# Ranks of the expert dispatch moved ahead of the last chunk's values, and destinations ahead of the logits' copy

## The chip, the core and the metric

One core of a Trainium2 chip runs the whole program. The time is device microseconds of one execution; three timed runs of the kernel before gave 2087.83 to 2091.14 us, median 2089.78. One further execution was profiled. The engines are named by their work: TensorE (matmul and transposes), VectorE, ScalarE, GpSimd (also issues the indirect DMAs) and SyncE (issues the other DMAs).

## What is computed

32 images of 224 x 224 x 3 are turned into 14 x 14 patch tokens each, 77 text tokens are put behind them (273 tokens of 192 values per sequence), and each sequence goes through an attention block with decay and a mixture of 8 experts, of which each token uses 2:

```python
h = tok(x, W, b)                                  # shifted patches, one matrix product
h = concatenate([h, txt], axis=1)                 # 32 x 273 x 192
h = h + attn(layernorm(h), ...)                   # linear attention with decay, then a gated MLP
h = h + ffn(layernorm(h), router_w, w1, b1, w2, b2)

# ffn, for each token:
probs = softmax(flat @ router_w.T)                # 8 logits
top_w, top_i = top_k(probs, 2); top_w /= top_w.sum(-1)
for e in range(8):
    w_e = sum(top_w * (top_i == e))
    out += w_e * (gelu(flat @ w1[e] + b1[e]) @ w2[e] + b2[e])
```

## The kernel before

There are three stages, one after the other: `patches` (tokens to HBM), `sequences` (the attention block, and the dispatch of each token's row to its two experts' buffers in HBM) and `experts` (53 tasks of 384 rows of one expert). The change is in `sequences`.

A sequence has 273 tokens, cut in 3 chunks of 91 (`NCH`, `CH`). Five parts of the work, of five successive sequences, run in one period: the front half `f` (norm, latent, q/k and value products), the attention `a` (scores, masks, values, sums), the back half `b` (projection, second norm, hidden layer), the tail `t` (final norm, transposes of the rows, logits of the router, the two best experts and their one-hot) and `o` (ranks, destinations, scatter of the rows). There are 36 periods; the first four and the last six are written out, and 26 run in a loop of two periods a pass. The order of the work of each engine is the order of the code in its `period` function (VectorE has `period_begin` and `period_end`); engines meet by semaphores only. On VectorE the loop branches back between `period_begin` of one period and `period_end` of the next, that is right ahead of `places`. The periods after the last front half are called the draining periods here: the first of them still has scores, the next has `b`, `t` and `o`, the next `t` and `o`, the last `o` alone.

The steps that the change touches:
- `ranks` (L1372, TensorE) multiplies the one-hot of the picked experts with a matrix of ones under the diagonal and a matrix of ones. The result says how many tokens ahead in the chunk, and how many in it, go to each expert. It is written to a PSUM bank of 512 floats.
- `places` (L847, VectorE) reads it and adds the fill of the experts' buffers (`base`, which it carries on). Its first instruction is L851, its last (L854) raises `rk_read`.
- `destinations` (L856, VectorE) picks the ranks of each token's two experts (L857), reduces (L858), converts to integers (L859) and writes the two weights (L861, L862). The last raises `dest_done`, for which GpSimd's `scatter` (L1168) waits; its DMAs are L1176.
- `logits_in` (L822, VectorE) copies the router's logits of the next sequence out of PSUM (L824) and raises `lg_read`; `top` finds the best two (L830 to L840). ScalarE takes `top_done` in `Tail.top` (L1062), between `sums(2)` and the copy of the transposes.
- `x_t` (L1230, TensorE) transposes the front half's `x_n` into banks 2 and 3. It waits for `lg_read`, since the logits lie in bank 2, and for `rk_read`, since the ranks lie in bank 3. Before it, `ranks` waits for `fl_a`, since bank 3 also held the transposed rows.
- `residual` (L1163, GpSimd) adds `h_again` and `x1` (L1166), ahead of `scatter`.

The scores use banks 0, 1, 4 and 5 (`SC`); `norm2_t` transposes into banks 4 and 5, and the q/k products use 7, 4 and 5.

Of the kernel before, what the change touches and what calls it, by code (L numbers as in the profile page):

```python
# [10 lines left out]
CH = 91  # L11
NCH = L // CH
# [4 lines left out]
E, F = 8, 768  # L17
# [66 lines left out]
class Memory:  # L84
# [31 lines left out]
    def c(self, name, p=128):  # L116
        a, b = CONST_AT[name]
        return self.cst[0:p, a:b]
# [253 lines left out]
def sequences(nc, mem, I, out):  # L372
# [13 lines left out]
    with ExitStack() as ctx:  # L386
        mem.ctx = ctx
        sb, sem, X, Y, c = mem.sb, mem.sem, mem.X, mem.Y, mem.c
# [63 lines left out]
        st_mm, st_d, sc_mm, sc_d, pv_mm = sem("state_mm"), sem("state_masked"), sem("score_mm"), sem("score_masked"), sem("pv_mm")  # L452
# [7 lines left out]
        fl_t, fl_a, lg_mm, lg_read = sem("flat_transposed"), sem("flat_t_copied"), sem("logits_mm"), sem("logits_read")  # L460
        top_done, ew_tanh, oh_done, rk_mm, rk_read, dest_done = (sem("top_done"), sem("top_tanh"), sem("one_hot_done"), sem("rank_mm"),
                                                                sem("rank_read"), sem("dest_done"))
# [7 lines left out]
        bank = mem.ps  # L470
# [87 lines left out]
        def _(dve):  # L558
# [36 lines left out]
            for k in range(2):  # L595
                wb = qkw[:, k, :].unsqueeze(1).to_broadcast([CH, NCH, DH])
                s(V.tensor_tensor(COS[:, :, k, :], cosc, wb, ALU.mult))
                for half in range(2):
                    o = slice(half * 8, half * 8 + 8)
# [195 lines left out]
            class Tail:  # L795
# [50 lines left out]

                def places(self):  # L847
                    self.wait(rk_mm)
                    before = bank[3][0:CH, 0:NCH * E].rearrange("p (c e) -> p c e", c=NCH)
                    total = bank[3][0:CH, 32:32 + NCH * E].rearrange("p (c e) -> p c e", c=NCH)  # L850
                    self.place(V.tensor_tensor(base[:, 1, :], base[:, 0, :], total[:, 0, :], ALU.add))  # L851
                    self.place(V.tensor_tensor(base[:, 2, :], base[:, 1, :], total[:, 1, :], ALU.add))
                    self.place(V.tensor_tensor(rk[:, :, :], before, base[:, :, :], ALU.add))
                    V.tensor_tensor(base[:, 0, :], base[:, 2, :], total[:, 2, :], ALU.add).then_inc(rk_read, 1)  # L854
# [34 lines left out]
            def period_end(f_, a_, b_, t_, o_):  # L889
                f, a = f_ and Front(f_), a_ and Attention(a_)  # L890
                b, t, o = b_ and Back(b_), t_ and Tail(t_, Tail.NORM), o_ and Tail(o_)
                if o:
                    o.places()
                if t:
                    t.logits_in()
                if o:
                    o.destinations()
                if t:
                    t.top()
                if a:  # L900
                    a.sums(0, 2, 0)
                    a.sums(2, 1, 6).then_inc(att_done, 1)
                    a.end()
                if f:
                    f.head_norm(b)
                    f.features(0)
                    if b:
                        b.half_silu(2)
                    f.features(1)
                    if b:  # L910
                        b.hidden_of_half(2)
                    f.features(2)
                    if b:
                        b.half_silu(3)
                        b.hidden_of_half(3)
                    f.gate_argument()
                elif b:
                    for m in range(2):
                        b.hidden(m)
                    for m in range(2, 4):  # L920
                        b.half_silu(m)
                        b.hidden_of_half(m)
# [285 lines left out]
        def _(pe):  # L1208
            MM, TR = nc.tensor.matmul, nc.tensor.transpose
# [146 lines left out]
            class Tail:  # L1356
# [15 lines left out]
                def ranks(self):  # L1372
                    self.wait(oh_done)
                    src = ohs[:, :, :].rearrange("p c e -> p (c e)")
                    MM(bank[3][0:CH, 0:NCH * E], c("before", CH), src, start=True, stop=True)
                    MM(bank[3][0:CH, 32:32 + NCH * E], c("ones", CH), src, start=True, stop=True).then_inc(rk_mm, 1)

            def period(f_, a_, b_, t_, o_):
                f, a = f_ and Front(f_), a_ and Attention(a_)
# [21 lines left out]
                if t:  # L1401
                    if b:
                        b.wait(pr_d)
                    t.flat_t()
                if a:
                    a.values(2, [0])
                    a.sums_t(0)
                if o:
                    if t:
                        t.wait(fl_a)  # L1410
                    o.ranks()
                if t:
                    t.logits()
                if a:
# [1 line left out]
                if f:  # L1416
                    if t:
                        t.wait(lg_read)
                    if o:
                        o.wait(rk_read)  # L1420
                    f.x_t()
                if a:
                    a.values(2, [2])
# [1 line left out]
                if f:  # L1425
                    f.latent()
                if b:
                    b.norm2_t()
                if a:
                    a.sums_t(2)  # L1430
                if f:
                    f.qk(b)
                    if a:
                        a.wait(att_done)
                    f.rest()
# [288 lines left out]
```

## Time and profile before

| | us |
|---|---|
| three timed runs | 2089.78, 2091.14, 2087.83 |
| profiled execution | 2090.61 |
| its span, first to last instruction | 2088.5 |
| patches stage, about | 37 to 302 |
| sequences stage, about | 302 to 1437 |
| experts stage, about | 1438 to the end |

| engine | busy us | share of the span |
|---|---|---|
| TensorE matmul | 1906.6 | 91% |
| TensorE weight load | 1649.6 | 79% |
| VectorE | 1344.0 | 64% |
| ScalarE | 1156.4 | 55% |
| GpSimd | 761.4 | 36% |

The times of a stage are read in the timeline, which lists for each engine its instructions with their start, their duration and, in brackets, how long the engine was idle before and which instruction ended that. Matmuls are pipelined, so that one starts before the one ahead of it has ended; the start times count. Neighbours of one line are merged to one row with a count.

### The profile page before, as it was taken

How to read it: one execution, taken by the hardware profiler on the slowest of the kernel's cores; microseconds unless marked ns; L12 is line 12 of the kernel's file. 1: busy time of each engine (PE TensorE's matmuls, PEld its weight loads, DVE VectorE, ACT ScalarE, POOL GpSimd, SP SyncE). 2: the span in 40 equal slices, each digit the busy share in tenths (PEclk: the TensorE clock that was granted, in tenths of full speed). 3: DMA queues.
4: the chain of work that ended last, by engine and by line, in shares of the span. 5: the costliest groups of instructions: out<-in, count | busy, mean ns of one | idle time of the engine just before them, and what ended most of it. 6: DMA issues, size and time to landing. Idle time of an engine off the chain costs nothing. (4 is left out here: it accounts for less than half of the span.)

```text
span 2088.5 us, 46697 instructions
## 1 busy us (share of the span) xinstructions
PE 1906.6 (91%) x15392; PEld 1649.6 (79%) x15392; DVE 1344.0 (64%) x4451; ACT 1156.4 (55%) x2670; POOL 761.4 (36%) x702
## 2 busy tenths in 40 slices
PE   3899479999999999999999999972999999999997
PEld 3897267777777777777777777752999999999997
DVE  4222458988889898989898989842444444444442
ACT  2554346666666666666676766622545454454542
POOL 4100011343434343444444444431344443444444
PEclk9999759999999999999999999985999999999999
DMA  9862300111111111111111111115778878787884
GB/s 249 161 132 60 75 9 18 30 33 29 33 29 33 29 33 29 33 29 33 29 33 29 33 29 33 34 30 152 175 185 183 190 176 194 173 195 178 187 186 91
DMA packets 211702, 187.47 MB, mean 90 GB/s; under 512 B 52532, under 2 KB 192792, under 8 KB 211544
## 3 DMA queue, kind: packets, MB, share of 16 engines
q1 hardware_dynamic: 179480, 157.11, 28.3%
q0 software_dynamic: 32112, 29.23, 9.7%
q14 instruction: 81, 0.66, 0.1%
q8 instruction: 29, 0.48, 0.1%
HBM read 140.31 MB, written 48.09 MB: 90 GB/s over the span
## 5 line engine op out<-in xcount | busy, mean ns | idle before, releaser
L1633 POOL DMA_INDIRECT out<-task_out,task_ids x159 | 266.5, 1676 | 390.8 <-DVE task_out L1566 334.9
L1675 PE MATMUL psum<-task_w,task_hidden 128*128 128x192 f32 x1908 | 318.9, 326 | 0.5 <-DVE task_out L1564 0.5
L1675 PEld LDWEIGHTS psum<-task_w,task_hidden 128*128 128x128 f32 x1908 | 308.9, 190 | 0.8 <-issue 0.8
L1176 POOL DMA_INDIRECT dispatched<-rows,dest x192 | 220.0, 1146 | 106.7 <-issue 55.2
L1342 PE MATMUL psum<-back_t,w 96*128 96x273 f32 x1024 | 249.3, 396 | 2.5 <-ACT back_t L1039 2.5
L1342 PEld LDWEIGHTS psum<-back_t,w 96*128 96x128 f32 x1024 | 194.6, 191 | 52.3 <-ACT qk L995 7.9
L1592 ACT ACTIVATE task_w_hi<-task_w 128x768 fp32r<-128x768 f32 x106 | 83.8, 838 | 258.0 <-DMA task_b<-expert_b 258.0
L1602 ACT ACTIVATE task_hidden<-psum,task_b 128x384 f32<-128x384 f32 x318 | 182.2, 580 | 78.9 <-PE psum L1664 77.8
L1139 POOL TENSOR_TENSOR v_ext<-v,gate_tmp 91x576 f32<-91x576 f32 x32 | 37.3, 1165 | 406.1 <-DVE gate_tmp L710 406.1
L1564 DVE TENSOR_TENSOR task_out<-psum,task_b 128x192 f32<-128x192 f32 x159 | 56.8, 358 | 147.2 <-PE psum L1675 147.2
L352 PE MATMUL psum<-w_class,pixels_t 128*128 128x192 f32 (+1 forms) x840 | 140.6, 334 | 11.9 <-DVE pixels_t L255 11.9
L1549 DVE TENSOR_TENSOR task_x_t_lo<-psum,task_x_t_hi 128x384 fp32r<-128x384 f32 x53 | 29.6, 558 | 188.1 <-ACT task_x_t_hi L1597 187.9
L352 PEld LDWEIGHTS psum<-w_class,pixels_t 128*128 128x128 f32 (+1 forms) x840 | 115.9, 163 | 25.7 <-issue 12.1
L742 DVE TENSOR_TENSOR scores<-psum,cst 91x546 f32<-91x546 f32 x192 | 129.4, 714 | 5.7 <-PE psum L1287 5.7
L1664 PE MATMUL psum<-task_x_t_hi,task_w_hi 128*128 128x384 f32 x318 | 115.4, 363 | 7.8 <-DVE task_x_t_tail L1552 7.7
L1542 DVE TENSOR_TENSOR task_w_lo<-task_w,task_w_hi 128x768 fp32r<-128x768 f32 x106 | 96.9, 956 | 37.5 <-ACT task_w_hi L1592 34.0
L1664 PE MATMUL psum<-task_x_t_lo,task_w_hi 128*128 128x384 f32 x318 | 107.6, 338 | 0.0
L1664 PE MATMUL psum<-task_x_t_hi,task_w_lo 128*128 128x384 f32 x318 | 107.5, 338 | 0.0
L1664 PE MATMUL psum<-task_x_t_tail,task_w_lo 128*128 128x384 f32 x318 | 107.3, 337 | 0.0
L1664 PE MATMUL psum<-task_x_t_tail,task_w_hi 128*128 128x384 f32 x318 | 107.1, 337 | 0.0
L1349 PE MATMUL psum<-w,ffn_hidden 128*91 128x192 f32 x512 | 104.1, 326 | 0.3
L250 DVE TENSOR_TENSOR emb<-psum,tok_bias 128x192 f32<-128x192 f32 (+1 forms) x56 | 19.9, 355 | 120.1 <-PE psum L352 100.8
(217 smaller groups left out, 4506.5 us busy)
## 6 DMA issues: line engine op xcount, KB each, us to landing
task_w<-in_ffn_w SPq DMA_DIRECT2D x53, 576.0 KB, 4.3
task_w<-in_ffn_w SPq DMA_DIRECT2D x53, 384.0 KB, 4.5
task_w<-in_ffn_w SPq DMA_DIRECT2D x106, 192.0 KB, 4.5
pixels<-in_x SPq DMA_DIRECT2D x28, 672.0 KB, 12.1
task_rows<-dispatched SPq DMA_DIRECT2D x53, 288.0 KB, 3.4
h<-tokens SPq DMA_DIRECT2D x34, 204.8 KB
h_again<-tokens SPq DMA_DIRECT2D x34, 204.8 KB
out<-h SPq DMA_DIRECT2D x32, 204.8 KB
```

The costliest lines, as they stand in the source:

```text
L352: last = nc.tensor.matmul(bank[r0:r1, 0:D], xt[:, u % 2, hh, c * 128 + r0:c * 128 + r1], wv[:, hh, rowclass[hh], col, c * D:(c + 1) * D], ...
L742: V.tensor_tensor(sm[:, q % 2, r:r + 2, :].rearrange("p r (g t) -> p r g t", g=GR), mem.psum[0:CH, SC[r]:SC[r] + 2, 0:GR * CW].rearrange(" ...
L1176: PO.indirect_dma_start(out=mem.xs, out_offset=bass.IndirectOffsetOnAxis(ap=di[:, t.lane, q, j:j + 1], axis=0), in_=row[:, t.lane, j, q, : ...
L1342: last = MM(bank[FB[m] + j][:, 0:L], w12[:, kk, j, m * 128:(m + 1) * 128], xb[:, kk, :], start=(kk == 0), stop=(kk == 1))
L1349: MM(bank[2 + q][0:CH, 0:D], hid[:, m, q * CH:(q + 1) * CH], w3[:, m, :], start=(m == 0), stop=(m == 3))
L1542: V.tensor_tensor(w1s[1][:, p, kk, :], w1[:, p, kk, :], w1s[0][:, p, kk, :].bitcast(f32), ALU.subtract).then_inc(w1_lo, 1)
L1564: V.tensor_tensor(ys[:, p, q, :], DOWN[q % 2][:, 0:D], b2[:, p, :], ALU.add).then_inc(y_add, 1)
L1592: nc.scalar.activation(w1s[0][:, p, kk, :], w1[:, p, kk, :], ACT.Copy).then_inc(w1_hi, 1)
L1602: nc.scalar.activation(hid[:, p, m, :], UP[m % 4][:, 0:T], ACT.Gelu, bias=b1[:, p, m:m + 1]).then_inc(gelu, 1)
L1633: nc.gpsimd.indirect_dma_start(out=out, out_offset=bass.IndirectOffsetOnAxis(ap=ids[:, u % 4, q:q + 1], axis=0), in_=ys[:, p, q, :], in_of ...
L1664: last = MM(UP[m % 4][:, 0:T], w1s[w][:, p, kk, m * 128:(m + 1) * 128], xts[x][:, p, :], start=(n == 0), stop=(n == len(parts) - 1))
L1675: last = MM(DOWN[q % 2][:, 0:D], hid[:, p, m, q * 128:(q + 1) * 128], w2[:, p, m, :], start=(m == 0), stop=(m == NM - 1))
```

## The change

`ranks` writes bank 5 in place of bank 3, and `places` reads it there. On TensorE `ranks` moves from behind the first group of the last chunk's values to right ahead of it. There it waits for the last mask of the scores, since these lie in bank 5, and no more for `fl_a`. The wait for `rk_read` goes from `x_t` to `norm2_t` and to the q/k products, which are the next to write bank 5. On VectorE `destinations` moves from behind `logits_in` to ahead of it. Nothing that is computed changes.

```diff
                 def places(self):
                     self.wait(rk_mm)
-                    before = bank[3][0:CH, 0:NCH * E].rearrange("p (c e) -> p c e", c=NCH)
-                    total = bank[3][0:CH, 32:32 + NCH * E].rearrange("p (c e) -> p c e", c=NCH)
+                    before = bank[5][0:CH, 0:NCH * E].rearrange("p (c e) -> p c e", c=NCH)
+                    total = bank[5][0:CH, 32:32 + NCH * E].rearrange("p (c e) -> p c e", c=NCH)
...
                 if o:
                     o.places()
+                if o:
+                    o.destinations()
                 if t:
                     t.logits_in()
-                if o:
-                    o.destinations()
                 if t:
                     t.top()
...
                 def ranks(self):
                     self.wait(oh_done)
                     src = ohs[:, :, :].rearrange("p c e -> p (c e)")
-                    MM(bank[3][0:CH, 0:NCH * E], c("before", CH), src, start=True, stop=True)
-                    MM(bank[3][0:CH, 32:32 + NCH * E], c("ones", CH), src, start=True, stop=True).then_inc(rk_mm, 1)
+                    MM(bank[5][0:CH, 0:NCH * E], c("before", CH), src, start=True, stop=True)
+                    MM(bank[5][0:CH, 32:32 + NCH * E], c("ones", CH), src, start=True, stop=True).then_inc(rk_mm, 1)
...
                     t.flat_t()
+                if o:
+                    if a:
+                        a.wait(sc_d, 2 * NCH - 1, 2 * NCH)
+                    o.ranks()
                 if a:
                     a.values(2, [0])
                     a.sums_t(0)
-                if o:
-                    if t:
-                        t.wait(fl_a)
-                    o.ranks()
                 if t:
                     t.logits()
                 if a:
...
                 if f:
                     if t:
                         t.wait(lg_read)
-                    if o:
-                        o.wait(rk_read)
                     f.x_t()
...
                 if b:
+                    if o:
+                        o.wait(rk_read)
                     b.norm2_t()
                 if a:
                     a.sums_t(2)
                 if f:
+                    if o:
+                        o.wait(rk_read)
                     f.qk(b)
```

The order of the instructions of TensorE in the loop, from the values' first wait to the router's logits; `scores` masked by VectorE raise `score_masked`, `L479` is a register operation of a wait. Before:

```order
L479 REGISTER_ALU [waits score_masked]
L1302 MATMUL psum<-qk_feat_t,states 128x91 [waits att_sum_copied]
L1305 MATMUL psum<-scores,v_ext 32x91 x4
L479 REGISTER_ALU
L1315 MATMUL psum<-cst,att_sum_t 91x128 [waits att_sum_copied,score_masked]
L1315 MATMUL psum<-cst,att_sum_t 91x128 x2
L479 REGISTER_ALU [waits flat_t_copied]
L1375 MATMUL psum<-picked,cst 91x24 [waits one_hot_done]
L1376 MATMUL psum<-picked,cst 91x24
L1368 MATMUL psum<-w_router,back_t 91x96 [waits flat_t_copied]
```

And of the change, the same place:

```order
L479 REGISTER_ALU [waits score_masked]
L1375 MATMUL psum<-picked,cst 91x24 [waits one_hot_done]
L1376 MATMUL psum<-picked,cst 91x24
L479 REGISTER_ALU [waits score_masked]
L1302 MATMUL psum<-qk_feat_t,states 128x91 [waits att_sum_copied]
L1305 MATMUL psum<-scores,v_ext 32x91 x4
L479 REGISTER_ALU
L1315 MATMUL psum<-cst,att_sum_t 91x128 [waits att_sum_copied,score_masked]
L1315 MATMUL psum<-cst,att_sum_t 91x128 x2
L1368 MATMUL psum<-w_router,back_t 91x96 [waits flat_t_copied]
```

The two matmuls of the ranks now stand ahead of the values, behind the same wait for the masked scores, and the logits follow the transposed sums directly.

VectorE in the loop, right behind its branch; `rows` are the weights in the rows to be sent:

```order
-L479 REGISTER_ALU
-L824 COPY logits<-psum 91x24 [waits logits_mm]
 L857 TENSOR_TENSOR rank_picked<-one_hot,rank 91x48
 L845 REGISTER_ALU
...
 L861 TENSOR_SCALAR rows<-top_w 91x3 [waits top_tanh]
 L862 TENSOR_SCALAR rows<-top_w 91x3
+L479 REGISTER_ALU
+L824 COPY logits<-psum 91x24 [waits logits_mm]
 L830 MAX top_logits<-logits 91x8 [waits logits_read]
 L830 MAX top_logits<-logits 91x8 x2
```

The copy of the logits, with its wait, has moved behind the five instructions of the destinations, and the maxima follow it at once.

## Rows read from the trace of the kernel before

**Rows 1.** Timeline of TensorE, one period: start us, us, engine, line, [idle <-releaser].
```profile
936.83 0.45 PE L1302 MATMUL psum<-qk_feat_t,states 128*128 128x91 f32 x2 [0.22 <-DVE scores L742]
...
937.90 0.27 PE L1375 MATMUL psum<-picked,cst 91*91 91x24 f32 x2
...
939.83 0.67 PE L1216 MATMUL psum<-cst,x_n 91*96 91x91 f32 x6
...
943.09 2.10 PE L1245 MATMUL psum<-w_latent,latent 128*91 128x384 f32 x6
...
962.42 0.67 PE L1216 MATMUL psum<-cst,att 91*96 91x91 f32 x6 [0.53 <-DVE h L793]
```

**Rows 2.** Timeline of VectorE, the same period.
```profile
938.37 0.16 DVE L851 TENSOR_TENSOR expert_fill<-expert_fill,psum 91x8 f32<-91x8 f32 x1 [1.68 <-PE psum L1376]
...
939.42 0.18 DVE L824 COPY logits<-psum 91x24 f32<-91x24 f32 x1 [0.30 <-PE psum L1368]
...
939.52 1.07 DVE L857 TENSOR_TENSOR rank_picked<-one_hot,rank 91x48 f32<-91x48 f32 x1
...
944.45 1.84 DVE L673 TENSOR_REDUCE qk_ss<-qk_sq 91x24 f32<-91x384 f32 x3
```

**Rows 3.** Sequencer of VectorE on L503: count, durations ns, first and last start.
```profile
L503 DVEq COMPARE_BRANCH  x1: 63/63/63, 935.0 to 935.0; - x1
L503 DVEq FUSED_REGOPS  x1: 63/63/63, 937.8 to 937.8; - x1
```

**Rows 4.** Timeline of VectorE, the draining periods.
```profile
1354.45 1.00 DVE L859 CAST dest<-dest_f 91x6 int32<-91x6 f32 x1
...
1404.05 0.16 DVE L851 TENSOR_TENSOR expert_fill<-expert_fill,psum 91x8 f32<-91x8 f32 x1 [2.75 <-PE psum L1376]
...
1406.80 0.16 DVE L862 TENSOR_SCALAR rows<-top_w 91x3 f32<-91x3 f32 x1
...
1409.51 0.16 DVE L851 TENSOR_TENSOR expert_fill<-expert_fill,psum 91x8 f32<-91x8 f32 x1 [0.90 <-PE psum L1376]
...
1410.79 0.16 DVE L862 TENSOR_SCALAR rows<-top_w 91x3 f32<-91x3 f32 x1
```

**Rows 5.** Timeline of GpSimd, the steady period and two draining ones.
```profile
939.25 1.27 POOL L1166 TENSOR_TENSOR h_plus_x<-h_again,x 91x576 f32<-91x576 f32 x1
...
1354.16 1.27 POOL L1166 TENSOR_TENSOR h_plus_x<-h_again,x 91x576 f32<-91x576 f32 x1
...
1407.89 1.08 POOL L1176 DMA_INDIRECT dispatched<-rows,dest  x1 [6.09 <-DVE rows L862]
```

**Rows 6.** Timeline of TensorE, the draining periods.
```profile
1355.42 0.68 PE L1216 MATMUL psum<-cst,x_n 91*96 91x91 f32 x6
...
1357.53 5.80 PE L1342 MATMUL psum<-back_t,w 96*128 96x273 f32 x24 [1.11 <-ACT back_t L1039]
...
1379.83 1.15 PE L1216 MATMUL psum<-cst,x_n 91*96 91x91 f32 x6 [0.93 <-ACT x_n L1034]
...
1382.33 8.36 PE L1342 MATMUL psum<-back_t,w 96*128 96x273 f32 x24 [1.36 <-ACT back_t L1039]
...
1401.35 1.15 PE L1216 MATMUL psum<-cst,rows 91*96 91x91 f32 x6 [4.54 <-DVE rows L818]
...
1403.21 0.50 PE L1375 MATMUL psum<-picked,cst 91*91 91x24 f32 x2 [0.71 <-ACT back_t L1054]
```

**Rows 7.** Timeline of ScalarE, the draining periods.
```profile
1356.76 0.21 ACT L1062 ACTIVATE top_w<-top_w 91x3 f32<-91x3 f32 x1 [1.12 <-DVE top_w L836]
...
1356.87 0.60 ACT L1039 ACTIVATE back_t<-psum 96x546 f32<-96x546 f32 x1
...
1381.57 0.20 ACT L1062 ACTIVATE top_w<-top_w 91x3 f32<-91x3 f32 x1 [1.79 <-DVE top_w L836]
```

**Rows 8.** Sequencer of GpSimd on L386: count, durations ns, first and last start.
```profile
L386 POOLq DRAIN  x1: 5457/5457/5457, 1431.3 to 1431.3; - x1
```

**Rows 9.** The page's granted TensorE clock, tenths, 40 slices of the span.
```profile
PEclk9999759999999999999999999985999999999999
```

## The prediction

> **What bounds the kernel now.** I read the timelines of all engines through one period of the sequences stage first, then its last four periods, where the pipeline runs dry. The patches stage and the experts stage hold none of the moved instructions, so only their start can shift.
>
> In the steady stretch the reader is to see a ring. TensorE begins the transposes of `att` at 962.42, after an idle stretch of 0.53 us that VectorE's write of `h` (L793) ends [rows 1]. Going back on VectorE, there is no gap of more than a few hundredths from the last reduction of the squares (within the group at 944.45, which ends at 946.29) to that write: 16 us of back-to-back work [rows 1, 2]. That last reduction waits for ScalarE's third square and so for the q/k products, which TensorE starts at 943.09 [rows 1]. These stand in an unbroken row behind the matmul at 936.83, which waits for VectorE's last mask of the scores (L742) [rows 1], and that mask ends the VectorE work that begins behind `h`. So the period is: VectorE to the mask, TensorE to the q/k products, ScalarE, VectorE again.
>
> The idle stretch that the change aims at, 1.68 us of VectorE before L851 [rows 2], lies beside that ring: TensorE works through it (936.83 to 943.09), and what VectorE does until 944.45 is only read later. What could be bound by it are three readers: TensorE's transposes of `x_n` at 939.83, which wait for the logits to be copied (939.42 + 0.18 = 939.60, slack 0.23) [rows 1, 2]; ScalarE's small tanh L1062; and GpSimd's scatter.
>
> **The steady periods, part by part.** The ranks' two matmuls move ahead of the last chunk's first values. Both waited for the same mask already, so the new wait for it starts nothing later; the total of TensorE's work up to the logits is the same. Exchanging neighbours of 128 and 91 columns can cost or save a few hundredths per period; over 28 periods I bound it by -1 and +1 us and take 0. The two moved waits for the ranks' reading stand behind the transposes at 939.83 [rows 1], and by 938.6 the ranks are read: nothing.
>
> From the first rank matmul to L851 are 937.90 to 938.37, 0.47 us [rows 1, 2]. Moved to 936.83 the ranks arrive at 937.30, 1.07 earlier. Every second period VectorE can't use all of that: it branches back at 935.0, and its next instruction runs at 937.8, 2.8 us later [rows 3]. L851 then starts at about 937.9, half a microsecond earlier.
>
> The Trainium skill says this too: "Runtime: NRT & Kernel Launch", section Instruction fetch mechanics, has a taken branch force a fetch of its target before execution can go on. By that rule the gain at L851 is 0.5 in the looping period and 1.07 in the other; without it, 1.07 in both. The trace agrees, by the 2.8 us.
>
> Then come the destinations, now ahead of the logits. Undisturbed, L851 to L862 take 1409.51 to 1410.79, 1.28 us [rows 4]. In the steady period they take longer, since L857 lasts 1.07 [rows 2]: it starts 0.27 after GpSimd's residual L1166 (939.25, 1.27 long) and ends with it [rows 2, 5]. In the changed kernel L857 runs at about 938.6, before the residual, so 0.9 us of VectorE time goes too, and the maxima start right behind the logits, 1.4 us earlier than now. What is late next: the sums (L751) wait for TensorE's transposes, and the reductions for the squares. The ring does not move. Gain in the steady periods: 0.
>
> The price: if all three small instructions are through before GpSimd starts its residual, the logits are copied as now at 939.42. L862 starts at 937.9 + 1.28 = 939.18, against 939.25 [rows 4, 5]: 0.07 us of margin, less than the readings scatter by from pass to pass. In a pass without it the conversion L859 or the scalings behind it start under the residual, as L859 did once at 1354.45, where it took 1.00 in place of under 0.2 and ended with the residual (1354.16 + 1.27) [rows 4, 5]. The logits' copy then starts at about 940.6, ends at 940.8, and the transposes of `x_n` come 1.0 us late, on the ring. One pass of the twelve with a branch I count as hit, +1.0; bounds 0 and +12.
>
> **The draining periods** are where the gain is: there is no front half any more, and TensorE waits for others.
> - The last period with scores. ScalarE idles 1.12 us for L1062, whose operand comes from VectorE's maxima, and only then copies (0.11 later, 1356.87) the transposes [rows 7] on which TensorE waits for the hidden layer, 1.11 us [rows 6]. These transposes were done at 1355.42 + 0.68 = 1356.10 [rows 6]. With the destinations (L859 alone ends at 1355.45) out from between logits and maxima, the copy can start at 1356.15: -0.7.
> - The next one. Transposes done at 1379.83 + 1.15 = 1380.98 [rows 6], L1062 ran at 1381.57, and so the copy at 1381.68 [rows 7]; now 1381.03, if it again comes right behind: -0.65.
> - The last but one. The ranks stand behind ScalarE's copy, at 1403.21; the transposes of the rows, started at 1401.35, end at 1402.50 [rows 6]. The ranks can follow at 1402.3 to 1402.5, 0.7 to 0.9 earlier. From there L851 comes 0.84 later (1404.05) and L862 1.28 behind it: 1404.5 in place of 1406.80 [rows 4]. GpSimd's scatter, which waited for L862 and began 1.09 us after it at 1407.89, starts 2.3 earlier [rows 5].
>
> After this scatter GpSimd waits for it to land, scatters the last sequence, waits again and drains for 5.46 us, until 1431.3 + 5.46 = 1436.75 [rows 8]; the experts' first load follows. So GpSimd ends the stage, and 0.7 + 0.65 + 2.3 = 3.7 us come off its end. SyncE's chain (table, idle rows) gains less: behind the 1.35 only what the logits gain by the ranks' leaving (0.6) and the maxima by the destinations' (0.6), 2.5 in all. I take it to stay ahead of GpSimd's end; if it takes over, the gain is 2.5. Bounds: 0, if the landing of the last scatter is held by the idle rows stored at the same time, and 4.6, a quarter above the sum.
>
> A second unknown is TensorE's clock: its granted share is full in the steady slices and falls to 0.5 in the slice of the drain [rows 9], which means the lower level, 1.2 GHz, for part of it, after TensorE had idled between short pieces. The hidden layer's 24 matmuls take 8.36 us in the second draining period and 5.80 in the first [rows 6]. The moved work shifts against the slow stretch, so I bound this term by -2.6 and +2.6 and take 0.
>
> **Sum.** The profiled execution took 2090.61. 2090.61 + 0 - 3.7 + 1.0 = 2087.9. It stands 0.83 above the median shown (2089.78), so the forecast of a median is 2087.1.
>
> **Rivals.**
> - *The contention takes over.* If L851 comes 0.1 later than I have it, or the instructions around the branch cost a little more than in the unrolled code, L861 and L862 start under the residual in every looping pass: 12 x 1.0 = +12, so 2087.1 - 1.0 + 12 = 2098. It decides from 0.07 us on. For it speaks how small this margin is, and L857 and L859 held to the residual's end; against it, that the margin is positive in the pass I read, and that without a branch L862 starts at 937.3 + 1.28 = 938.6, well before it.
> - The Trainium skill has a rule that speaks for it: "GPSIMD Engine Reference", section Specifications, has GpSimd's SBUF interfaces shared with VectorE, with contention for instructions with two SBUF inputs or in a two-port mode; "VectorE: DVE Perf Modes", section The perf-mode tier table, gives one-source fp32 instructions in SBUF, as L859, L861 and L862 are, a faster mode. By that rule all three can be held, and by a rule for two-input instructions alone none would be. The trace agrees, by the 1.00 us of L859.
> - *The clock gives more.* If the shorter idle stretches keep TensorE at full speed through the hidden layer of the second draining period, another 2.6 come off: 2084.5.
> - *Nothing arrives.* The drain's gain is lost to a longer landing, to half clock, or to the experts' loads: 2090.61 + 0 - 0.83 = 2089.8. For it speaks that the idle rows and the last scatter share the DMA engines; against it, that GpSimd waits for its own queue only.
>
> **How the numbers follow.** Forecast 0.55, contention 0.20, clock 0.12, nothing 0.13. A measurement of this kernel can tell about 0.2% (4.2 us) from no change, so faster means below 2085.6. The forecast's own range is 2084.5 to 2090; about a quarter of it, and the clock case, are faster: 0.28. Slower is the contention case and a little for what I don't see: 0.22. The rest, 0.50, is the same. The range reaches from 2083 to 2098, which leaves out the upper half of the contention case and the ends of the clock's bounds.
>
> **What would show it.** L851 idles 0.5 (no branch) and about 1.2 us (branch); L857 takes 0.19 in nearly all periods; the period (from one transposing of `att` to the next) stays within 0.05. The first load of the experts stage comes near 1434.5. L1062's idle time in the draining periods goes. Wrong would be: a period that is longer by 0.5 on average with TensorE idle before `x_n`, L859 to L862 of about 1 us (contention); a shorter steady period (then the ring is not what I say); or a scatter that starts earlier while the experts' first load does not.

## The result, and the profile of the changed kernel

The changed kernel is slower by half a percent. Its eight timed runs have a median of 2101.86 us (2094.48 to 2107.80), those of the kernel before in the same comparison 2090.68 (eight runs, 2087.83 to 2098.39). The ratio is 1.0053, with a 95% interval of 1.0039 to 1.0068. The median lies above the predicted range (2083 to 2098). The runs of the changed kernel fall in two groups: four take 2094.5 to 2098.0 us with a mean granted TensorE clock of 0.958 to 0.961, four take 2105.7 to 2107.8 with 0.952 or 0.953. The profiled execution is one of the first group, 2097.99 us with 0.959; that of the kernel before had 0.961.

The first view cuts the two spans into stretches. The columns are the stretch, its length, the busy time of the five engines' rows with their counts, the granted clock (PEclk), the DMA share and GB/s. In the kernel before: 30 periods, from the first transposes of `att` to those of the first draining period; from there to the end of GpSimd's last scatter; that scatter's landing; GpSimd's drain and the start of the experts stage, to its first load of rows.

```profile
303.75:1342.84 1039.09, 1011.88 (x9727) 800.82 (x9725) 920.14 (x3379) 697.59 (x1885) 418.76 (x465) 1.00 0.11 30
1342.84:1425.04 82.20, 51.45 (x365) 42.17 (x365) 38.01 (x160) 18.23 (x54) 33.98 (x43) 0.79 0.19 51
1425.04:1431.30 6.26, 0.00 (x0) 0.00 (x0) 0.00 (x0) 0.00 (x0) 0.00 (x1) 0.50 0.98 188
1431.30:1438.29 6.99, 0.00 (x0) 0.00 (x0) 0.00 (x0) 0.00 (x0) 0.00 (x0) 0.50 0.01 2
```

And the same four stretches of the changed kernel:

```profile
302.18:1355.26 1053.08, 1022.00 (x9727) 807.60 (x9725) 908.26 (x3379) 697.34 (x1885) 394.12 (x465) 0.99 0.10 30
1355.26:1434.07 78.81, 50.83 (x365) 41.69 (x365) 37.34 (x160) 18.35 (x54) 34.11 (x43) 0.80 0.18 52
1434.07:1437.88 3.81, 0.00 (x0) 0.00 (x0) 0.00 (x0) 0.00 (x0) 0.00 (x0) 0.50 0.94 223
1437.88:1444.88 7.00, 0.00 (x0) 0.00 (x0) 0.00 (x0) 0.00 (x0) 0.00 (x0) 0.50 0.35 70
```

The reader is to see three things. The draining periods gave 3.39 us (82.20 to 78.81), close to the 3.7 of the forecast. The landing of the last scatter was another 2.45 shorter (6.26 to 3.81), but it scatters: in the profiles below it is 3.3 to 5.2 whatever the order, and the 6.26 of the kernel before is the longest of all. And the 30 periods, where the forecast was a gain of 0 and one held pass, lost 13.99 us. With 1.57 us less before them and 0.9 more in the experts stage, both without a cause in the change, that is the 7.5 us by which the spans differ (2088.5 to 2096.0).

The next view shows single periods of the changed kernel, with the same columns; an undisturbed period with a branch took 34.42 us before.

```profile
512.50:548.60 36.10, 35.25 (x325) 28.03 (x326) 31.34 (x115) 22.99 (x62) 13.01 (x17) 0.95 0.10 30
861.94:897.45 35.51, 33.72 (x325) 26.62 (x325) 31.21 (x115) 22.99 (x62) 13.09 (x17) 1.00 0.11 30
932.32:942.30 9.98, 9.77 (x135) 8.15 (x136) 8.37 (x30) 5.66 (x15) 4.38 (x8) 1.00 0.15 43
942.30:952.60 10.30, 10.30 (x59) 8.48 (x60) 4.33 (x29) 3.67 (x11) 8.01 (x8) 0.50 0.19 56
932.32:971.52 39.20, 38.35 (x326) 30.56 (x326) 30.22 (x115) 23.09 (x62) 13.01 (x17) 0.87 0.10 28
1006.38:1040.89 34.51, 33.66 (x326) 26.63 (x326) 30.25 (x115) 22.99 (x62) 13.06 (x17) 1.00 0.11 31
1075.75:1111.86 36.11, 35.24 (x325) 28.04 (x325) 30.23 (x115) 22.98 (x62) 13.00 (x17) 0.95 0.10 30
```

Of the twelve periods with the loop's branch, four are 0.9 to 1.1 us longer than 34.51, the length of an undisturbed one here, at full clock (442, 583, 861, 1146; that at 861 is shown), together 4.0. Three contain a stretch at half clock, the lower of TensorE's two levels, 1.2 GHz in place of 2.4: 10.3 us of it in the period at 932, 3.4 in those at 512 and 1075, together 7.9 us more than three undisturbed ones. The one at 512 is a held pass too. The rest, 2.1, is about 0.07 us in each of the 28 periods that compute ranks, also in those written out. A clock line like that of [rows 9] hides all this: its slice is 52 us wide, and 10 us at half clock in it still print as 9. Note also that in the 9.98 us before the clock fell TensorE was busy for 9.77. The clock didn't fall in an idle stretch.

A held period and one that is not, on VectorE (start us, duration us, engine, line; in brackets the idle time before and what ended it):

```profile
872.03 0.16 DVE L851 TENSOR_TENSOR expert_fill<-expert_fill,psum 91x8 f32<-91x8 f32 x1 [1.39 <-PE psum L1376]
...
873.17 0.17 DVE L859 CAST dest<-dest_f 91x6 int32<-91x6 f32 x1
873.25 1.24 DVE L861 TENSOR_SCALAR rows<-top_w 91x3 f32<-91x3 f32 x1
...
874.48 0.17 DVE L824 COPY logits<-psum 91x24 f32<-91x24 f32 x1
...
1016.27 0.16 DVE L851 TENSOR_TENSOR expert_fill<-expert_fill,psum 91x8 f32<-91x8 f32 x1 [1.18 <-PE psum L1376]
...
1017.56 0.16 DVE L862 TENSOR_SCALAR rows<-top_w 91x3 f32<-91x3 f32 x1
1017.81 0.18 DVE L824 COPY logits<-psum 91x24 f32<-91x24 f32 x1
```

GpSimd in the same two periods:

```profile
873.19 1.28 POOL L1166 TENSOR_TENSOR h_plus_x<-h_again,x 91x576 f32<-91x576 f32 x1
...
1017.64 1.27 POOL L1166 TENSOR_TENSOR h_plus_x<-h_again,x 91x576 f32<-91x576 f32 x1
```

At 1017.56 the last destination starts 0.08 ahead of the residual and is through in 0.16. At 873.25 L861 starts 0.06 behind it and ends with it (873.19 + 1.28 = 874.47), and the logits' copy comes 1.1 later. That is the answer to [rows 2, 5]: the contention that stretched L857 to 1.07 us there, behind the logits' copy and so at no cost, now stands ahead of it. What decides is the delay between VectorE's branch and its next instruction, that of [rows 3], called its fetch from here on. In the held pass it took 3.0 us:

```profile
L503 DVEq COMPARE_BRANCH  x1: 63/63/63, 868.9 to 868.9; - x1
L503 DVEq FUSED_REGOPS  x1: 63/63/63, 871.9 to 871.9; - x1
```

In the undisturbed pass it took 2.8 (1013.4 to 1016.2). Over the twelve passes it took 2.79 to 2.88 us in seven and 2.90 to 3.10 in five, and exactly these five (at 442, 512, 583, 861 and 1146) have a held instruction.

### The profile page after: what moved, and what is told of

It reads as the page before. It is cut to its first block and busy times, and to the rows that moved or that the text cites. A ratio compares the mean times of both kernels' runs of the same rounds, so it can differ in the third digit from the quotient of the medians.

```text
span 2096.0 us, 46727 instructions
## 1 busy us (share of the span) xinstructions
PE 1916.6 (91%) x15392; PEld 1656.8 (79%) x15392; DVE 1331.6 (64%) x4451; ACT 1157.3 (55%) x2670; POOL 737.2 (35%) x702
## 5 line engine op out<-in xcount | busy, mean ns | idle before, releaser
L1176 POOL DMA_INDIRECT dispatched<-rows,dest x192 | 195.4, 1018 | 66.2 <-issue 57.8
L1305 PE MATMUL psum<-scores,v_ext 91*32 91x91 f32 x2304 | 94.1, 256 | 0.6 <-DVE states L734 0.6
```

What stands on the lines that cost most here:

```text
L1176: PO.indirect_dma_start(out=mem.xs, out_offset=bass.IndirectOffsetOnAxis(ap=di[:, t.lane, q, j:j + 1], axis=0), in_=row[:, t.lane, j, q, : ...
L1305: last = MM(to[32 * r:32 * r + 32, t], ve[:, q, 4 * g + r, :], sm[:, q % 2, r, t], start=(q == 0), stop=True)
```

## The experiments

The kernels were measured in three groups (e1 to e4, e5 to e8, e9 to e11), and those of one group share their runs of the kernel before; the ratio is against those. A comparison across groups is weaker than one within. "Clock" is the mean granted clock of the timed runs, lowest to highest; "periods" is the length of the 30 periods in the profiled execution (1039.09 before), and the last column how much of them it ran at half clock, behind the first of them (before: nothing).

| kernel | runs | median us | ratio, 95% interval | clock | periods us | half clock us |
|---|---|---|---|---|---|---|
| changed | 8 | 2101.86 | 1.0053 (1.0039 to 1.0068) | 0.952 to 0.961 | 1053.1 | 17.1 |
| e1 ranks only | 12 | 2097.66 | 1.0035 (1.0020 to 1.0049) | 0.955 to 0.962 | 1051.1 | 20.5 |
| e2 residual waits | 6 | 2103.84 | 1.0071 (1.0050 to 1.0091) | 0.946 to 0.955 | 1061.2 | 44.4 |
| e3 split | 5 | 2099.16 | 1.0036 (1.0023 to 1.0049) | 0.953 to 0.957 | 1053.9 | 30.7 |
| e4 waits swapped | 10 | 2095.57 | 1.0020 (1.0005 to 1.0035) | 0.957 to 0.962 | 1048.2 | 10.2 |
| e5 dummy ranks | 5 | 2104.42 | 1.0081 (1.0067 to 1.0094) | 0.956 to 0.961 | 1048.0 | 0 |
| e6 dummy transposes | 8 | 2095.77 | 1.0031 (1.0021 to 1.0042) | 0.960 to 0.962 | 1045.0 | 0 |
| e7 VectorE unrolled | 6 | 2096.19 | 1.0034 (1.0022 to 1.0046) | 0.955 to 0.957 | 1050.4 | 23.9 |
| e8 destinations only | 4 | 2126.22 | 1.0170 (1.0146 to 1.0195) | 0.956 to 0.961 | 1081.8 | 20.5 |
| e9 ranks, wide | 9 | 2096.54 | 1.0033 (1.0022 to 1.0045) | 0.959 to 0.962 | 1046.2 | 0 |
| e10 ranks between | 11 | 2092.05 | 1.0015 (1.0001 to 1.0029) | 0.956 to 0.963 | 1041.7 | 0 |
| e11 draining only | 11 | 2085.46 | 0.9982 (0.9969 to 0.9996) | 0.961 mostly, 0.957 to 0.963 | 1039.5 | 0 |

The kernel before had medians of 2089.90, 2088.86 and 2089.34 in the three groups. In the first, 20 of its 22 runs had a clock of 0.961 or 0.962 and took 2087.3 to 2091.5; the two others, with 0.957 and 0.954, took 2094.4 and 2097.8. In the second none of 13 was below 0.961, in the third two of 25 were below 0.960 (0.956 and 0.958). So the clock can fall in the kernel before too, but seldom.

My theory after reading the trace (A): the held passes are the loss, and the falls of the clock follow from them. The rival (B): the new order on TensorE makes the clock fall by itself.

**e1, the destinations put back behind the logits.**

```diff
                 if o:
                     o.places()
-                if o:
-                    o.destinations()
                 if t:
                     t.logits_in()
+                if o:
+                    o.destinations()
```

> Ranks stay early and in bank 5; destinations go back behind the logits. Theory A (in passes with the loop's branch the destinations meet GpSimd's residual, and the copy that TensorE waits for stands behind them; the drops of TensorE's clock in the loop follow from that): no period longer than 34.95 us, no half clock in the loop, only the 0.07 us in each loop period left (26 x 0.07 = +1.8 us) less what the ranks alone save in the draining periods (0 to 2 us): ratio to before 0.999 to 1.001. Rival B (the new order on TensorE itself costs the time and drops the clock): half clock in the loop again, ratio 1.004 to 1.006.

Nothing ahead of the logits' copy is held any more (L824 starts at 11.4 us of its period, apart from the two slowed ones; L857, behind it again, is held as before), and the clock falls all the same, in the profiled execution twice:

```profile
996.17:1005.90 9.73, 9.50 (x134) 7.99 (x134) 8.29 (x29) 5.42 (x13) 4.38 (x8) 1.00 0.15 44
1005.90:1016.10 10.20, 10.20 (x66) 8.58 (x59) 3.84 (x27) 3.90 (x13) 6.23 (x7) 0.50 0.15 42
996.17:1035.33 39.16, 38.29 (x326) 30.62 (x326) 30.13 (x115) 23.07 (x62) 13.01 (x17) 0.87 0.09 28
```

The twelve timed runs line up by clock: the two with 0.961 and 0.962 took 2088.65 and 2091.16, the four with 0.955 2101.4 to 2103.6. So A falls as the whole cause, and B stands: the ranks' place alone costs 0.35%, and most of it is half clock: the two slowed periods, 39.16 and 39.13, are 9.3 of the 12.0 us by which the 30 periods grew.

**e2, the residual made to wait for the destinations.**

```diff
                 if b:
                     root(b.n, 1, x1_ss, x1_rs)
+                    if o:
+                        waiter(pool, o.n)(dest_done)
                     residual(b)
```

> The changed kernel with one wait more: GpSimd's residual waits for the destinations' last instruction, so the two can't overlap. Theory A: residual starts at 11.4 to 11.5 us of a branch period in place of 11.25, no instruction of the destinations longer than 0.25 us, periods 34.5 and 34.9 throughout, the draining gain of 3.4 us kept: ratio 0.998 to 1.000. Rival B (the order on TensorE, or the destinations' own time ahead of the logits' copy): 1.004 to 1.006 as before. Rival C (the residual, late by 0.2 us, is itself on a path): periods with the branch 0.2 us longer, ratio 1.000 to 1.002.

The held instructions are gone, as A and C said of them. In the period at 1083.58, L862 runs undisturbed and the residual 0.25 behind its end:

```profile
1094.94 0.16 DVE L862 TENSOR_SCALAR rows<-top_w 91x3 f32<-91x3 f32 x1
1095.01 0.17 DVE L824 COPY logits<-psum 91x24 f32<-91x24 f32 x1
```

```profile
1095.35 1.27 POOL L1166 TENSOR_TENSOR h_plus_x<-h_again,x 91x576 f32<-91x576 f32 x1 [0.48 <-DVE rows L862]
```

The period is 34.51 long, so the late residual costs nothing (C falls). But the kernel is no faster than the changed one; its ratio, 1.0071, is if anything worse. In the loop stand five stretches of half clock, one of them in the first of these periods:

```profile
866.25:905.39 39.14, 38.29 (x325) 30.59 (x325) 30.21 (x115) 23.08 (x62) 13.04 (x17) 0.87 0.10 28
1083.58:1118.09 34.51, 33.66 (x326) 26.63 (x326) 30.26 (x115) 22.99 (x62) 13.07 (x17) 1.00 0.11 31
```

The two rows price such a stretch: 39.14 - 34.51 = 4.6 us for 10.2 us at half clock. Why the clock fell more often here than in the changed kernel is not settled.

**e3, the destinations split around the logits' copy** (`rows_numbers` holds L859 to L862).

```diff
                 if o:
                     o.destinations()
                 if t:
                     t.logits_in()
+                if o:
+                    o.rows_numbers()
```

> Only the product and the sum of the destinations stand ahead of the logits' copy; the copy to integers and the two weight columns follow behind it. Theory A: in branch passes the last of the early instructions ends by 11.2 us, before or as the residual starts at 11.25, so the logits' copy stays at 11.43; what the residual holds is behind that copy and costs nothing: ratio 0.998 to 1.001, at most one or two passes held. Rival B: 1.004 to 1.006.

The loop has no held copy of the logits, the mechanism is as A had it, and the time is not: three stretches of half clock, ratio 1.0036. One pass shows which instructions the residual holds (it runs from 874.50 here; L861 of this kernel is L859 of the others):

```profile
874.67 0.18 DVE L824 COPY logits<-psum 91x24 f32<-91x24 f32 x1 [0.43 <-PE psum L1372]
874.77 1.03 DVE L861 CAST dest<-dest_f 91x6 int32<-91x6 f32 x1
```

**e4, the order of TensorE's two waits ahead of the ranks exchanged.**

```diff
                 if o:
+                    o.wait(oh_done)
                     if a:
                         a.wait(sc_d, 2 * NCH - 1, 2 * NCH)
                     o.ranks()
...
                 def ranks(self):
-                    self.wait(oh_done)
                     src = ohs[:, :, :].rearrange("p c e -> p (c e)")
```

> The changed kernel with TensorE's wait for the one-hot sums ahead of its wait for the last mask, in place of behind it. If the 0.07 us that each loop period has gained is the second wait's register arithmetic between the mask and the first rank product, it goes: 15.09 in place of 15.16 us from the att transposes to the q/k products, 26 x 0.07 = 1.8 us less than the changed kernel, ratio 1.0045 with the held passes still there (A). If it is the position of the products themselves, 15.16 stays and the ratio is 1.0053.

Half of it came: 34.44 in place of 34.51 in the periods with the branch, 34.85 in the others, as in the changed kernel (34.86). Three passes were held, and one stretch of half clock stands in a period written out, at 1321.6. The ratio, 1.0020, is better than expected by either, because the clock fell less often (0.957 to 0.962). The ranks stand in the same place as in the changed kernel, so this is not explained. I draw no more from it than that register arithmetic is not the whole 0.07.

**e5, the kernel before with the rank products computed twice**, the second time where the change has them and for nobody.

```diff
+                if o and a:
+                    a.wait(sc_d, 2 * NCH - 1, 2 * NCH)
+                    o.ranks_again()
                 if a:
                     a.values(2, [0])
                     a.sums_t(0)
```

> The kernel before, with nothing moved, and the rank products computed a second time early (ahead of the last chunk's first values, into bank 5, where nobody reads them). Theory B (four short products of 24 columns, and the waits ahead of them, in this place make the stretch of TensorE thin enough that its clock falls, whatever VectorE does): half clock in the loop in the profile or in most timed runs, each stretch of 10.24 us costing 4.5 us, 0.07 us more in each loop period, ratio 1.002 to 1.006. Theory A (the clock falls because passes are held by the residual): no half clock, ratio 1.000 to 1.001.

**e6, the same place filled with three transposes.**

```diff
+                if o and a and t:
+                    a.wait(sc_d, 2 * NCH - 1, 2 * NCH)
+                    o.wait(oh_done)
+                    for q in range(NCH):
+                        TR(bank[5][0:KD, q * CH:(q + 1) * CH], row[:, t.lane, 0, q, 0:KD], ident)
```

> The same place in the kernel before, filled with three transposes of 91 columns into bank 5 in place of the four short products. If it is what TensorE streams there that matters, the clock stays up in the loop (ratio 1.000 to 1.002, from the 0.07 us per period or a little more); if it is that the values, transposes and logits behind it come some 0.35 us later, the clock falls as with the short products (ratio 1.002 to 1.006).

The filled place in e5 and in e6 (TensorE; L1302 are the values behind it):

```profile
904.07 0.34 PE L1381 MATMUL psum<-picked,cst 91*91 91x24 f32 x2
904.26 0.32 PE L1382 MATMUL psum<-picked,cst 91*91 91x24 f32 x2
904.42 0.44 PE L1302 MATMUL psum<-qk_feat_t,states 128*128 128x91 f32 x2
```

```profile
904.59 0.44 PE L1409 MATMUL psum<-cst,rows 91*96 91x91 f32 x3
904.86 0.39 PE L1302 MATMUL psum<-qk_feat_t,states 128*128 128x91 f32 x2
```

Both push the values back by about a third of a microsecond (904.42 - 904.07 = 0.35, 904.86 - 904.59 = 0.27) and make every period with ranks longer, by 0.3 and 0.2 us and not by the expected 0.07: the 30 took 1048.0 and 1045.0 us at full clock, 8.9 and 5.9 more than before. That is what lifts the ratio of e6 to 1.0031, where the clock stayed up. On top of that, four of the five timed runs of e5 had a clock of 0.956 or 0.957 and took 2103.5 to 2108.4, against 2098.0 of the one at 0.961; all eight of e6 had 0.960 to 0.962. So the short products bring the clock down in a kernel in which VectorE's order is that of before (none of the 13 runs of the kernel before in this group was below 0.961), and the transposes in their place do not. The profiled execution of e5 is the one at 0.961, so where its clock fell in the others was not seen.

**e7, VectorE's periods written out**, `periods(dve, ...)` replaced by a plain loop over 36 periods.

> The changed kernel with VectorE's periods written out, so that it has no branch. Theory A: the copy starts at 9.37 us in every period, the destinations end by 10.9 us, no instruction is held by the residual, and the held passes' 1.0 us each (7 in the profiled run) go. What is left is the clock: if that falls without held passes as well (theory B), the ratio is 1.002 to 1.005 and half clock shows in the loop; if the held passes made it fall, 0.998 to 1.000.

Without the branch no instruction is held (apart from the second slowed period L851 runs at 9.3 to 9.6 us of a period and L862 by 11.0), and the clock falls in all six runs, 0.955 to 0.957: the reading for B. The draining part is 78.67, as in the changed kernel. The periods without a half-clock stretch are mostly 34.48 and 34.66 long, 69.14 a pair, against 69.22 before (34.42 and 34.80) and 69.37 in the changed kernel (34.51 and 34.86). So nearly all of the 11.3 us by which the 30 periods grew is the price of the 23.9 us at half clock (10.8, by the two rows of e2), and the 0.07 a period is not a fixed price of the ranks' place.

**e8, VectorE's order alone**, with the ranks in their old place and bank.

> Only VectorE's order is changed; the ranks stay where they were, behind the last chunk's first values. The reads of the rank sums start at 10.37 us of a period, the destinations' last instructions then lie at 11.5 to 11.7, inside the residual (11.25 to 12.5) in every period: held each time, the logits' copy at 12.6 in place of 11.42, and 1.1 us more in each of some 26 periods, +28 us: ratio 1.012 to 1.016. If the residual doesn't hold them, only their own 0.8 us stand ahead of the copy and the copy is at 11.8: +0.4 us a period, ratio 1.004 to 1.006.

Every period with ranks is held, as here (VectorE, then GpSimd):

```profile
890.24 1.03 DVE L859 CAST dest<-dest_f 91x6 int32<-91x6 f32 x1
...
891.32 0.17 DVE L824 COPY logits<-psum 91x24 f32<-91x24 f32 x1
```

```profile
889.97 1.26 POOL L1166 TENSOR_TENSOR h_plus_x<-h_again,x 91x576 f32<-91x576 f32 x1
```

Periods of 35.54 and 36.05 in place of 34.42 and 34.80, 1.2 us in each, give some 33 of the 42.7 us by which the 30 periods grew; the rest is again half clock (20.5 us of it). Here the clock fell elsewhere in the period, 13.2 to 14.5 us behind its start, after TensorE had waited for the copy:

```profile
1216.84 0.99 PE L1216 MATMUL psum<-cst,x_n 91*96 91x91 f32 x6 [1.16 <-DVE logits L824]
```

**e9, e1 with three transposes ahead of the ranks.**

```diff
                         a.wait(sc_d, 2 * NCH - 1, 2 * NCH)
+                    if a and t:
+                        for q in range(NCH):
+                            TR(bank[5][0:KD, q * CH:(q + 1) * CH], row[:, t.lane, 0, q, 0:KD], ident)
                     o.ranks()
```

> The kernel with only the ranks moved (destinations behind the logits), and ahead of the rank products three transposes of 91 columns into bank 5, whose result nobody reads. Theory B': the clock falls where what TensorE streams is thinned by the rank products that now stand ahead of the values; with the transposes beside them it stays up: granted clock 0.960 to 0.962 in nearly all runs, no half clock in the loop, though every period is longer by 0.2 to 0.35 us, ratio 1.002 to 1.005. Rival (the clock falls because the values and the logits come later than they did): clock 0.955 to 0.958 as with the ranks alone, or lower, and a ratio of 1.006 to 1.010.

As B' said. The clock of e1 (0.955 to 0.962) is back at 0.959 to 0.962, with no half clock in the loop of the profiled execution, although the values start later in the period than in e1. First e1 in the period that starts at 996.17, then e9 in that of 933.77, on TensorE:

```profile
1005.00 0.34 PE L1375 MATMUL psum<-picked,cst 91*91 91x24 f32 x2 [0.23 <-DVE scores L742]
1005.18 0.32 PE L1376 MATMUL psum<-picked,cst 91*91 91x24 f32 x2
1005.34 0.44 PE L1302 MATMUL psum<-qk_feat_t,states 128*128 128x91 f32 x2
```

```profile
942.53 0.44 PE L1410 MATMUL psum<-cst,rows 91*96 91x91 f32 x3
942.81 0.27 PE L1375 MATMUL psum<-picked,cst 91*91 91x24 f32 x2
942.92 0.32 PE L1376 MATMUL psum<-picked,cst 91*91 91x24 f32 x2
943.08 0.44 PE L1302 MATMUL psum<-qk_feat_t,states 128*128 128x91 f32 x2
```

The values (L1302) start 9.17 us into the period in e1 and 9.31 in e9. That speaks against lateness as the reason, as e6 does within its group. The time is hardly better than that of e1, since the transposes cost about what the clock had cost.

**e10, the ranks between the values and their transposes.**

```diff
                 if a:
                     a.values(2, [0])
+                if o:
+                    o.ranks()
+                if a:
                     a.sums_t(0)
```

> Ranks one step later: behind the last chunk's first values, ahead of its transposes (in the kernel before they stand behind both); bank 5; destinations behind the logits. Values start at 8.83 us of a period again, the ranks at about 9.6, the reads of the rank sums still meet no residual. If it is the ranks ahead of the values that thins the stretch in which the clock falls (half clock starts at 9.5 to 10.0 us of a period), the clock stays at 0.960 to 0.962 in most runs: ratio 0.999 to 1.001. If any earlier place does it, 0.955 to 0.958 and 1.003 to 1.005.

In between: seven of eleven runs have a clock of 0.960 to 0.963 (2087.3 to 2093.9 us), four 0.956 to 0.959 (2094.0 to 2099.6). The price is lower than that of e1, and doesn't vanish.

**e11, both moves in the draining periods alone** (on TensorE shown; VectorE by the same condition, the bank with it).

```diff
+                if o and not f:
+                    if a:
+                        a.wait(sc_d, 2 * NCH - 1, 2 * NCH)
+                    o.ranks(5)
                 if a:
                     a.values(2, [0])
                     a.sums_t(0)
-                if o:
+                if o and f:
                     if t:
                         t.wait(fl_a)
-                    o.ranks()
+                    o.ranks(3)
```

> Both moves made only in the periods that start no new sequence (written out, without a branch); the loop is that of the kernel before. The loop's periods stay 34.42 and 34.80, no held instruction, no half clock in the loop; the draining periods keep the 3.4 us that the changed kernel gained there: ratio 0.997 to 0.999 (2083 to 2087 us). If the gain of the drain was only another phase of the clock or of the rows' transfer, 1.000.

```profile
300.42:1339.96 1039.54, 1012.15 (x9727) 800.91 (x9725) 920.58 (x3379) 697.89 (x1885) 419.21 (x465) 1.00 0.11 30
1339.96:1418.78 78.82, 51.08 (x365) 41.96 (x365) 37.09 (x160) 18.36 (x54) 34.17 (x43) 0.80 0.18 52
```

The loop is that of before (1039.5), the draining part that of the changed kernel (78.82 against 82.20). The median is 2085.46, 3.9 us below that of the kernel before and near the 3.4 that the draining periods give. The ratio is 0.9982 with an interval of 0.9969 to 0.9996, a small gain whose interval only just leaves out 1.

## Why the prediction was wrong

- *The ring, and a gain of 0 in steady periods*: right. L851 comes half a microsecond or a whole one earlier, L857 takes 0.20 in all periods, and none of the 30 periods is shorter than before.
- *The draining periods, -3.7*: right, 3.39 was measured, and 3.4 and 3.5 again in e11 and e7. The three parts (0.7, 0.65 and 2.3 in the forecast) came out as 0.67, 0.57 and 2.76, less 0.48 by which the hidden layer's 24 matmuls took longer (8.84 in place of 8.36): the last but one scatter started 3.52 us earlier. In e2 and e4, with both moves too, the part took 80.19 and 80.79 and gained only 2.0 and 1.4: their clock was at half for 17.1 us in the second draining period, against 10.2 in the kernel before, the changed one, e7 and e11. L1062 no longer holds ScalarE back, as these rows show that answer to [rows 7]:

```profile
1367.96 0.19 ACT L1062 ACTIVATE top_w<-top_w 91x3 f32<-91x3 f32 x1
1368.60 0.62 ACT L1039 ACTIVATE back_t<-psum 96x546 f32<-96x546 f32 x1 [0.45 <-PE psum L1216]
```

- *"One pass of the twelve with a branch I count as hit"*: mis-sized. The margin of 0.07 was right (0.08 was measured), but five passes were held, about 1 us each: 5 in place of 1. I took the fetch of one pass, 2.8 us [rows 3]. In the trace of before, ten of the twelve took 2.78 to 2.85, and two took 2.97 and 3.10 (below); in the changed kernel five were 2.90 or more. With a margin of 0.07 the spread has to be read, not one value.

```profile
L503 DVEq COMPARE_BRANCH  x1: 63/63/63, 1142.7 to 1142.7; - x1
L503 DVEq FUSED_REGOPS  x1: 63/63/63, 1145.8 to 1145.8; - x1
```

- *The contention's mechanism*, stated as a rival: right, and shown by e2 (made to wait, it is gone) and e7 (no branch, it is gone). It hit five passes and not all twelve. Alone it would have cost 4 to 5 us, 3 to 4 more than the forecast's +1.0. The page that the prediction names for the branch (the Trainium skill, "Runtime: NRT & Kernel Launch", section Instruction fetch mechanics) states the fetch only for a target that isn't in the current window of two pages, a condition that the prediction leaves out. Whether this target lies outside, no run shows; the delay itself stands in every pass.
- *"Exchanging neighbours ... I bound it by -1 and +1 us and take 0"*: the step that failed. At full clock the periods with ranks are about 0.07 us longer, +2.1 in all. More than that, with the ranks in this place TensorE's clock falls in the steady periods, for which the prediction had no term.
- *TensorE's clock, "I bound this term by -2.6 and +2.6 and take 0"*: the other half of the same failure, looked for in the drain alone. I took "full in the steady slices" [rows 9] as a reason that it would stay so. Each stretch of 10.2 us at half clock costs 4.6 to 4.7; the profiled execution has 17.1 us of it in the loop (+7.9, in part the same time as a held pass), and four of the eight timed runs, with a mean clock of 0.952 or 0.953 against its 0.959, more than that. e1, e7 and e2 show it without held passes, e5 without any real move, e6 and e9 that it stays up with transposes in place of the short products or ahead of them. This term, with a loss of 8 and more, is what carried the time past the range.

Added up for the profiled execution: 4.0 (held) + 7.9 (half clock) + 2.1 (exchange) in the 30 periods, -3.4 in the drain, -2.4 in the landing, -0.7 in the other stages: +7.5.

Left open: what exactly separates a kernel whose clock stays up from one in which it falls now and then. In all 16 falls inside the periods of the six profiles with early ranks (the changed kernel, e1 to e4, e7), the clock fell 9.3 to 10.0 us behind the start of a period, right behind the rank products and in all but one behind the start of the first values, with TensorE idle for only 0.2 to 0.5 us since the period's start. With the ranks in that very place five of the ten runs of e4 had 0.960 to 0.962, against three of the twelve of e1. e5 against e6 differs in the columns, in the number and in the time of the added products together. Which of these counts was not separated.

## What to carry to other kernels

An exchange of neighbours on TensorE that looks free can lower its clock, although the engine is busy nearly without a gap, in some executions and not in others; so time such a change in many runs and list the granted clock of each. Moving small instructions of VectorE ahead of a copy that is waited for exposes them to what GpSimd does at that moment; if the margin is hundredths, read the spread over all passes, at a branch above all. And where a change gives something in one part of a program alone, make it in that part alone.

## What the runs showed of the hardware

- The granted clock of TensorE fell to half with TensorE busy for 9.77 of the 9.98 us before (the period at 932.32), 9.50 of 9.73 in e1.
- GpSimd's addition of two SBUF tiles held VectorE's CAST (1.21 and 1.03 us in place of 0.17), TENSOR_SCALAR (1.24 for 0.16) and TENSOR_TENSOR with two SBUF inputs [rows 2] to its own end, but not the copy out of PSUM: 0.18 us at 874.67, inside the residual. The Trainium skill, "GPSIMD Engine Reference", section Specifications, names a two-port mode and two SBUF inputs as what contends. The trace agrees with it for TENSOR_TENSOR; for the other two it agrees if they ran in such a mode, which no run here shows. The copy from PSUM was free.
- Not every overlap holds. GpSimd's power of 91x3 values (L1146, about 0.9 us) ran over the whole of L857 in the twelve passes of the changed kernel with a branch, and L857, with its two SBUF inputs, took 0.20 in each. VectorE's FIND_INDEX8 took 0.16 under the residual in e2 (at 1095.87; the residual from 1095.35), as without it.
- From VectorE's branch to its next instruction passed 2.78 to 3.10 us over 24 passes of the two kernels.
